# Attention over 6250 keys: output transposes of three pairs placed directly behind the key projection

## The diff under test

In pairs 0, 1 and 2 the step F moves from the round of query tile 2, where it stood between the scores and the weighted values, to the round of query tile 1, directly behind K. Pair 3, the first two pairs of the first chunk and the steps behind the last chunk are unchanged, and so is A.

```diff
 ROUNDS = (
     ('S E0 E1 W0 W1 W2 W3 X M1 R0',
-     'S E0 V1 E1 Z K H L X B1',
-     'S E0 E1 F W4 W5 W6 C A X M0 Q',
+     'S E0 V1 E1 Z K F H L X B1',
+     'S E0 E1 W4 W5 W6 C A X M0 Q',
      'S E0 E1 V2 X B0'),
     ('S E0 E1 W0 W1 W2 W3 X M1',
-     'S E0 V3 E1 Z K H L X B1',
-     'S E0 E1 F W4 W5 W6 C A X M0',
+     'S E0 V3 E1 Z K F H L X B1',
+     'S E0 E1 W4 W5 W6 C A X M0',
      'S E0 E1 V4 X B0'),
     ('S E0 V5 E1 W0 W1 X M1',
-     'S E0 V6 E1 Z K H J0 L X B1',
-     'S E0 E1 F W2 W3 W4 A X R1 M0',
+     'S E0 V6 E1 Z K F H J0 L X B1',
+     'S E0 E1 W2 W3 W4 A X R1 M0',
      'S E0 E1 W5 W6 C X B0 J1 I'),
```

## The program it belongs to

```python
q = (M @ Wq.T).reshape(e, h, dh).transpose(1, 0, 2)        # M 512x512, 8 heads of 64
kv = x @ Wkv.T + bkv                                       # x 6250x256
k, v = jnp.split(kv, 2, axis=-1)
...
sim = jnp.einsum('hid,hjd->hij', q, k) * dh ** (-0.5)
sim = jnp.where(mask, sim, -1000000000.0)
attn = jax.nn.softmax(sim, axis=-1)
out = jnp.einsum('hij,hjd->hid', attn, v)
out = out.transpose(1, 0, 2).reshape(e, h * dh)
out = out @ Wo.T + bo
m = layer_norm(out + M)
ffn = jax.nn.relu(m @ W1.T + b1) @ W2.T + b2
z = layer_norm(ffn + m)
```

## Baseline

| | |
|---|---|
| median of 3 runs | 678.02 us |
| profiled execution, its span | 675.9 us |
| TensorE busy | 628.5 us (93%) |
| VectorE busy | 548.6 us (81%) |
| ScalarE busy | 363.6 us (54%) |
| GpSimd busy | 255.3 us (38%) |
| transposes (L953), one matmul of 128x128 | 273 ns, 112 in all |

### Profiler output for the unedited kernel

The page is one execution under the profiler, slowest core; times in us unless marked ns, Lnnn a source line. Parts: engine busy times, 40 slices in busy tenths (PEclk is TensorE's granted clock), DMA queues, the critical chain, the costliest instruction groups (busy, mean ns, idle before and its releaser), DMA issues.

```text
span 675.9 us, 10712 instructions
## 1 busy us (share of the span) xinstructions
PE 628.5 (93%) x3382; PEld 393.6 (58%) x3382; DVE 548.6 (81%) x797; ACT 363.6 (54%) x659; POOL 255.3 (38%) x312
## 2 busy tenths in 40 slices
PE   4999999999999999999999999999998786999996
PEld 3775565545565565655555566555654344688884
DVE  4889999999999999899999999899998826333334
ACT  5576566566665566556665565556564313333332
POOL 3662632264224632164226522363212405422224
PEclk9899999999999999999999999999999798899999
DMA  8079889888898899888997999888787981033221
GB/s 286 11 204 224 219 206 257 215 202 219 232 224 202 214 216 244 209 204 210 238 237 182 221 228 232 207 217 213 197 201 182 264 243 67 32 97 99 90 87 62
DMA packets 56099, 128.30 MB, mean 190 GB/s; under 512 B 15856, under 2 KB 20976, under 8 KB 55792
## 3 DMA queue, kind: packets, MB, share of 16 engines
q1 hardware_dynamic: 45296, 101.97, 59.2%
q10 hardware_dynamic: 10752, 25.70, 14.0%
HBM read 23.80 MB, written 1.05 MB: 37 GB/s over the span
## 4 chain that ended last, share of the span: by engine, by line
PE 55%; DVE 16%; SPq 11%; issue 5%; DMA 4%; ACT 4%; POOL 3%; ACTq 2%; DVEq 0%; POOLq 0%
PE tail L944 14%; PE slot L890 12%; SPq L387 10%; DVE st L745 7%; PE slot L1002 7%; PE slot L997 7%; PE tail L816 6%; PE slot L816 6%; DVE prob L734 4%; DMA pt<-st 2%; ACT prob L579 2%; PE tail L953 2%; ACTq L631 2%; DMA wq_raw<-in_wq 1%; PE slot L848 1%
## 5 line engine op out<-in xcount | busy, mean ns | idle before, releaser
L579 ACT ACTIVATE prob<-prob,negmax 128x896 f32<-128x896 f32 x224 | 233.6, 1043 | 199.0 <-DVE negmax L734 192.0
L734 DVE CUSTOM_DVE_ANT_0 prob<-slot,lower,negmax_old 128x896 f32<-128x896 f32 x224 | 246.2, 1135 | 24.8 <-PE slot L890 24.6
L745 DVE STREAM_TRANSPOSE st<-prob 128x896 f32<-128x896 f32 x224 | 235.3, 1089 | 11.5 <-DMA pt<-st 11.3
L944 PE MATMUL tail<-pt,val 128*64 128x512 f32 x784 | 183.9, 606 | 5.9 <-ACT outT_sb L610 4.7
L944 PEld LDWEIGHTS tail<-pt,val 128*64 128x64 f32 x784 | 51.5, 138 | 100.7 <-issue 93.7
L890 PE MATMUL slot<-k_hi,q_hi 64*128 64x448 f32 x448 | 94.6, 416 | 8.2 <-DVE negmax L734 4.3
L890 PEld LDWEIGHTS slot<-k_hi,q_hi 64*128 64x128 f32 x448 | 42.7, 184 | 75.6 <-issue 67.7
L890 PE MATMUL slot<-k_hi,q_lo 64*128 64x448 f32 x448 | 83.4, 364 | 0.0
L890 PE MATMUL slot<-k_lo,q_hi 64*128 64x448 f32 x448 | 83.1, 363 | 0.0
L467 POOL TENSOR_TENSOR total<-total,alpha 128x8 f32<-128x8 f32 x28 | 5.8, 207 | 186.1 <-ACT alpha L635 186.1
L489 POOL TENSOR_TENSOR k_lo<-k_raw,k_hi 128x896 fp32r<-128x896 f32 x27 | 57.1, 2114 | 3.9 <-POOL k_hi L486 0.2
(11 more groups left out here) (127 smaller groups left out, 846.0 us busy)
## 6 DMA issues: line engine op xcount, KB each, us to landing
pt<-st SPq DMA_DIRECT2D x672, 112.0 KB, 3.1
pt<-st ACTq DMA_DIRECT2D x224, 112.0 KB, 3.4
w_raw<-in_w SPq DMA_DIRECT2D x32, 256.0 KB, 2.8
x_raw<-in_x SPq DMA_DIRECT2D x13, 448.0 KB, 4.2
mask_raw<-in_mask SPq DMA_DIRECT2D x7, 448.0 KB, 4.8
mt_raw<-in_mt SPq DMA_DIRECT2D x2, 512.0 KB, 7.2
wo_raw<-in_wo SPq DMA_DIRECT2D x1, 1024.0 KB, 6.6
m_res<-in_mn SPq DMA_DIRECT2D x1, 1024.0 KB, 5.4
```

The lines of the kernel that those rows point to most:

```text
L579: nc.scalar.activation(unit, unit, ACT.Exp, bias=negmax[:, p, u:u + 1], scale=-1.0, accum_out=psumrow[:, p, u:u + 1]).then_inc(exp_done, 1)
L734: nc.vector.tensor_tensor_reduce(out=prob[:, i % 2, h].rearrange("p (b n) -> p b n", b=2), in0=slot[:, j, :, :HALF], in1=lower[:, i].rearr ...
L745: nc.vector.transpose(st[:, g].rearrange("p b (h k) (t i) -> p h k b t i", h=2, t=2)[:, h, :, :, t2], prob[:, i % 2, h].rearrange("p (k b ...
L944: last = nc.tensor.matmul(outT[DH * h:DH * h + DH], val[:, val_at(i, parity ^ (p < 0)), head(p, h)], moving, start=(i == 0), stop=(i == KT ...
```

## Expected

TensorE, in a loop with VectorE, was taken to bound the streaming part. 6 x (0.5 + 0.5 + 0.1) = 6.6 us at most, less a third for transfers, about 4.5 us, gave 682.5 us, range 678.6 to 686.5 us.

## Timing with the edit

The edit cost 0.99% of the run time.

The changed kernel takes 683.88 us (median of 6 runs, 683.33 to 686.42) against 677.76 us (6 runs, 677.14 to 679.22): a ratio of 1.0099 with a 95% interval of 1.0081 to 1.0117, or 6.1 us more. The profiled execution took 685.06 us, its span is 683.3 us. Of all executions on record one, of the kernel before, ran at a mean granted clock of 0.749 and took 792.97 us; no ratio here uses it.

What follows compares the result with a forecast made beforehand.

Steps and rivals of the forecast that it cites:

- TensorE's sum is unchanged and nobody is released earlier: Streaming part: the change removes no TensorE work, and VectorE adds the early transposes at its old place; no gain claimed.
- the third scores' delay passes to VectorE and back to TensorE: Pairs 0 to 2: third-round scores 0.58 us later delay VectorE's reduction, then TensorE's next pair, which had almost no slack.
- the delay is 0.58 us a pair and 0.5 us of it is paid after pairs 2 and 0: Four transposes delay third-round scores by 0.58 us; TensorE is late by about 0.5 us after pairs 2 and 0.
- The path named for pair 2: After pair 2, weighted values wait for ScalarE's output copy (0.81 us before), behind delayed exponentials; TensorE about 0.5 us late.
- pair 1 pays only 0.1 us: Pair 1: VectorE, held up by its transposes, met the scores without a wait, so TensorE is only about 0.1 us late.
- transfers give a third back, 4.5 us in place of 6.6: Pairs where a transfer held VectorE give back an estimated third of 6.6 us, leaving about 4.5 us.
- the prediction's undiscounted sum of 6.6 us: Six chunks, each losing 0.5, 0.5 and 0.1 us in three pairs: 6.6 us at most, before transfers give part back.
- The rival of the prediction: VectorE's transfer waits absorb the delay, earlier output-bank release removes occasional TensorE stalls: about 677.5 us; within 0.2% had chance 0.17.

## Afterwards

### Why the prediction had the right sign and sized two terms wrong

The main cause of the 6.1 us: the four transposes, set ahead of the scores of a pair's third round (query tile 2), make these scores 0.43 us later, and they start a chain that the change left as long as it was: VectorE's two reductions of these scores, an addition, two block transposes, the next reduction, then a free slot (one of the three places in PSUM for scores) for the next pair's first scores. The chain takes 7.68 us. TensorE had 7.74 us of work of its own over the same stretch, so the chain held nobody up; now it has 7.17 us of work and stalls 0.45 us. Moving VectorE's addition out of the chain, to ahead of the delayed reductions, with TensorE's order left as changed, took the kernel from 683.88 to 674.33 us.

**That TensorE's sum is unchanged and nobody is released earlier.** Right. From the second chunk to the last TensorE was busy 412.3 us before and 411.8 us after, while the stretch grew from 425.2 to 431.3 us. VectorE's addition kept its old place behind the delayed reduction, so the early result waited for it.

**That the third scores' delay passes to VectorE and back to TensorE.** Right, and it is the length of what stands ahead of them that counts. With three of the four transposes left out, the changed kernel took 679.17 us, 4.7 us less than with all four; the kernel before took 677.43 us, only 0.6 us less. A different operation moved to the same place in the kernel before, a 1.01 us step of the weighted values, made it 697.65 us.

**That the delay is 0.58 us a pair and 0.5 us of it is paid after pairs 2 and 0.** The size was a little too high. 0.58 us is the distance from the transposes to the weighted values; between key products and scores the same four take 0.43 us. Single matmuls tell neither: each is listed with 273 ns and four of them start within 0.6 us. The Trainium skill, "TensorE: Matmul & The Clock Gate", Part 4 (PE-mode transpose), gives about 275 ns for a 128x128 bf16 transpose inside a kernel, and the trace has nearly the same, 273 ns, for one in float32; the price of four in a row is had only from the distance between their neighbours. In the sixth chunk pair 0 grew from 18.16 to 18.58 us, and pairs 2 and 3 together from 37.24 to 37.66 us: 0.42 us each. The path named for pair 2 was right: in pair 3 TensorE's wait for ScalarE's copy of the output grew from 0.80 to 1.13 us.

**That pair 1 pays only 0.1 us.** This step was wrong. The prediction took it from one pair, in which VectorE was held up 1.48 us by a transfer ahead of its block transposes and so met the third scores without waiting. In the changed kernel's profile no transfer holds VectorE in that pair (18.62 us against 18.66), so how much of the delay such a hold hides was not seen. In the other chunks pair 1 behaves like pair 0: in the sixth it grew from 18.16 to 18.59 us, and VectorE waited 0.42 us for the scores even before the change. With the move in pair 1 alone, the kernel took 681.17 us against 677.66 us, and pair 1 of the sixth chunk 18.54 us.

**That transfers give a third back, 4.5 us in place of 6.6.** This step was wrong too; the third had been an estimate from no row. It and the one before made 682.5 us too low. A steady chunk grew by 0.42 + 0.43 + 0.12 + 0.30 = 1.27 us, 7.6 us in six. The irregular pairs of the kernel before, such as one of 18.66 us where 18.16 is usual, give back part. From the second chunk's first scores to those of the last pair, where steady chunks would make 5 x 1.27 + 0.97 = 7.3 us, the profiled executions took 425.2 and 431.3 us, 6.1 us more. So 1.2 us came back, a sixth. VectorE's waits for the transfers fell from 11.3 to 8.4 us on the page, which fits the prediction's reason; no run tests it. That the measured 6.1 us is near the prediction's undiscounted sum of 6.6 us is luck: that sum had pair 1 too low, the others too high, and nothing given back.

The rival of the prediction, 677.5 us by absorption in VectorE's waits for transfers, did not come about: a transfer holds VectorE in some pairs, whereas the stall behind the late scores stands in every pair 0, 1 and 2 of the six chunks of the changed kernel (0.45 to 0.47 us behind pairs 0 and 1, 0.19 or 0.20 us behind pair 2).

All distances here are from start to start. The Trainium skill, "Perfetto Trace Analysis", in its timeline of a Tensor engine instruction, has the start reported where the instruction begins to read its data, after its semaphores are satisfied, while the end is an estimate from its size. The trace agrees on the start: a stalled score matmul starts 0.23 us after the start of VectorE's accumulator read that frees its slot (427.14 and 427.37 in the changed kernel's pair shown). What it shows of the ends fits the page: the four early transposes are listed with 0.60 us, yet the scores behind them start after 0.53 us.

### What to carry to other kernels

When two engines feed each other, work out two lengths over the same stretch: the chain through the other engine, and the engine's own order. Here the longer one ended the stretch: once the chain was the longer, work ahead of its start cost its full length, and work behind it cost nothing while it fitted in the difference. Moving the producer of a result earlier brought nothing here until its consumer moved too, into idle time that the other engine already had. And take a wait that decides a term from several repetitions of a pair and not from one.

### What was not expected of the hardware

The chain kept its length in every kernel that left VectorE's order alone: 7.68 to 7.70 us in every pair 1 from the second chunk on where it bound, but for one of 8.43 us in which a transfer held VectorE for 2.11 us. TensorE's own order over the same stretch was meanwhile between 6.9 us (the early step of the weighted values) and 7.4 us (the kernel before with one transpose of four).

In two of the seven profiled executions the granted clock of TensorE fell once within the six chunks. With the transposes moved in pair 1 alone, the stretches were: before the fall, the one that holds it, and behind it (PE, PEld, DVE, ACT and POOL busy us, then the granted clock).

```profile
340.00:352.50 12.50, 10.95 (x68) 6.97 (x66) 11.25 (x17) 8.48 (x17) 4.71 (x7) 1.00 0.84 220
352.50:357.50 5.00, 4.98 (x14) 2.29 (x14) 4.48 (x7) 2.75 (x5) 0.11 (x1) 0.66 0.85 219
357.50:375.00 17.50, 16.69 (x100) 9.82 (x100) 14.61 (x22) 8.89 (x17) 10.42 (x9) 1.00 0.73 176
```

The 0.66 is a mean: read us by us, the granted clock was 0.50, the level of 1.2 GHz, from 353 to 356 us, and 1.00, that of 2.4 GHz, from 357 us on. Within the fall a row of two value-projection matmuls took 1.05 us instead of 0.62, and the round 7.64 us instead of 6.08, so it cost 1.56 us. TensorE had stalled 0.45 us and, ending 2.6 us after that, 1.12 us, just before the fall. In the kernel with the early step of the weighted values the same happened once, behind stalls of 0.76 and 1.14 us: 0.50 from 514 to 517 us, and again a round some 1.5 us longer. The same pair of stalls stands in the other chunks without a fall, and in the two profiles of the change the clock stayed at 1.00 through the six chunks. So the falls are no part of the 6.1 us of these profiles; what sets one off was not tested. Nor was the clock lower over whole executions: its mean was 0.979 to 0.988 in the six of the changed kernel and 0.979 to 0.989 in the 25 of the kernel before that the experiments were compared with.
